# One visit a step to the attention products, and the quantiser's upper comparisons split between ScalarE and VectorE

## The diff under test

All four slices of the attention products of step n-1 are now taken in turn 6 of step n; the visit of turn 1 is gone. Of the upper eight comparisons of a chunk the first stays as it is. For the other seven VectorE no longer compares: ScalarE computes relu(2^60 x (w - bound)), which is 0 below the bound and very large above it, and VectorE takes the minimum with the step height and adds it to the sum in one instruction. There are four buffers for ScalarE's output (`over`). The turns in which the levels run are moved, in the prelude too, and three tiles are placed elsewhere. The semaphore waits of GpSimd and of `chunk_scale` go by the new counters.

```diff
@@ -71,6 +71,8 @@
 
 SBUF_AT, SBUF_END = 16512, 229344
 KEPT_AT = 90784
+YS = 4
+FAR = 2.0 ** 60
 
 
 def after(engine, semaphore, value):
@@ -96,9 +98,10 @@
     ])
     staged = put(shared, [
         ("m_st", [P, 2, 2, 2, 2, P], F32R),
+        ("wn_in", [P, HP, 2, 2 * P], F32), ("over", [P, YS, CH], F32),
         ("xt_hi", [P, 2, HT, S], F32R), ("xt_lo", [P, 2, HT, S], F32R),
-        ("wn_in", [P, HP, 2, 2 * P], F32), ("wk_in", [P, HP, 2, C], F32), ("wr_in", [P, HP, 2, 2, ROPE], F32),
-        ("wq_hi", [P, HT, 2 * P], F32R), ("wq_lo", [P, HT, 2 * P], F32R), ("wkv_lo", [P, HT, P], F32R),
+        ("wk_in", [P, HP, 2, C], F32), ("wr_in", [P, HP, 2, 2, ROPE], F32),
+        ("wq_hi", [P, HT, 2 * P], F32R),
     ])
     kept = put(KEPT_AT, [
         ("q_bias", [P, NH], F32),
@@ -107,7 +110,7 @@
         ("qb", [P, TOK], F32R),
     ])
     quant = put(kept, [
-        ("w_in", [P, 2, CH], F32), ("w_n", [P, CH], F32), ("below", [P, NEG, CH], F32), ("above", [P, 2, CH], F32),
+        ("w_in", [P, 2, CH], F32), ("w_n", [P, CH], F32), ("below", [P, NEG, CH], F32), ("bounds", [P, POS], F32),
         ("w_neg", [P, CH], F32), ("w_pos", [P, 2, CH], F32), ("w_out", [P, 2, CH], F32), ("w_max", [P, 2, CH // BLK], F32),
         ("w_safe", [P, CH // BLK], F32), ("w_rcp", [P, CH // BLK], F32), ("minus1", [P, CH], F32),
     ])
@@ -123,6 +126,7 @@
         ("wkv", [P, HT, P], F32), ("bv", [P, NH], F32),
         ("x_all", [P, NT, H], F32), ("x_norm", [P, TB, H], F32),
         ("kv_f", [P, S], F32), ("wkv_hi", [P, HT, P], F32R), ("bqc", [P, 2], F32), ("bkvc", [P, 1], F32),
+        ("wq_lo", [P, HT, 2 * P], F32R), ("wkv_lo", [P, HT, P], F32R),
         ("bqn", [P, NH], F32), ("bqr", [P, NH], F32),
         ("st1", [P, TB, 6], F32), ("mv1", [P, TB, 2], F32), ("sd1", [P, TB], F32), ("rs1", [P, TB], F32), ("eps1", [P, 1], F32), ("fence1", [P, 1], F32), ("root1", [P, 1], F32),
     ])
@@ -540,14 +544,11 @@
                     tok = bass.ds((n // PAIRS) * S, S)
                     three(bank(t), (m["qe_hi"][:, s, t * P:(t + 1) * P], m["qe_lo"][:, s, t * P:(t + 1) * P]),
                           (m["kv_hi"][:, tok], m["kv_lo"][:, tok])).then_inc(score_psum, 1)
-                    if tau == 1 and not (isinstance(n, int) and n < 2):
-                        attend(n - 2, u, 2)
-                        attend(n - 2, u, 3)
                     if not (first and tau < 4):
                         transposes(k - 4, (tau + 4) % 8)
                     if tau == 6 and not first:
-                        attend(n - 1, 1 - u, 0)
-                        attend(n - 1, 1 - u, 1)
+                        for j in range(TB):
+                            attend(n - 1, 1 - u, j)
                     if tau == 0:
                         queries(n, 1, u)
                     if tau == 3 and not (isinstance(n, int) and n < 2):
@@ -578,8 +579,6 @@
             step(NP - 1, 1, last=True)
             for tau in range(4, 8):
                 transposes(8 * (NP - 1) + tau, tau)
-            attend(NP - 2, 0, 2)
-            attend(NP - 2, 0, 3)
             turn_weights(0, 0)
             turn_weights(0, 1)
             pe.wait_ge(probt_done, 8 * NP - 1)
@@ -717,23 +716,36 @@
                                bank(5).rearrange("p (a t q) -> p a t q", a=1, t=TB)[:, :, :, 0:C],
                                ACT.Copy).then_inc(c_done, 1)
 
+            OVER_AT = ((), ()), ((1,), (2, 3)), ((4, 5), (6, 7)), ((1, 2), (3, 4))
+            B2 = B - 1
+
             def prelude(b):
                 more = b + 1 < B
                 projection_hi(b, 0)
+                if b == 1:
+                    act.wait_ge(dve_consts, 2 + POS)
+                for i in OVER_AT[b][0]:
+                    over(b // B2, i)
                 m_hi(HP * b + 2)
                 projection_hi(b, 1)
                 if more:
                     turned_x_hi(b + 1, 0)
                     turned_x_hi(b + 1, 1)
+                for i in OVER_AT[b][1]:
+                    over(b // B2, i)
                 m_hi(HP * b + 3)
                 if not more:
                     queries_hi(0, 0, 0)
+                    over(1, 5)
                 projection_hi(b, 2)
                 kv_full(b)
                 if more:
                     turned_x_hi(b + 1, 2)
                     turned_x_hi(b + 1, 3)
                     m_hi(HP * b + 4)
+                else:
+                    over(1, 6)
+                    over(1, 7)
                 c_natural(b)
                 if more:
                     m_hi(HP * b + 5)
@@ -746,6 +758,14 @@
                 if not (isinstance(j, int) and j < 2):
                     act.wait_ge(score_psum, 4 * j - 4)
                 split_hi(m["qe_hi"][:, s, :], bank(6), bias=m["bias_now"][:, u, s:s + 1]).then_inc(q_hi, 1)
+
+            def over(n, i):
+
+                act.wait_ge(scaled, 4 * n + 4)
+                if i > YS:
+                    act.wait_ge(added, POS * n + i - YS + 1)
+                act.activation(m["over"][:, i % YS, :], m["w_n"][:, :], ACT.Relu, scale=FAR,
+                               bias=m["bounds"][:, i:i + 1]).then_inc(over_done, 1)
 
             def load_root_table(root, x):
 
@@ -783,6 +803,8 @@
                 act.activation(m["o_now"][:, :], m["osum"][:, bass.ds(b * S, S)], ACT.Identity,
                                bias=m["bv_sum"][:, 0:1]).then_inc(o_now_done, 1)
 
+            OVERS_AT = {2: (1,), 3: (2,), 5: (3, 4), 6: (5, 6), 7: (7,)}
+
             def step(n, u, first=False, last=False):
                 early = isinstance(n, int) and n < 2
                 for tau in range(8):
@@ -798,6 +820,8 @@
                                    accum_out=m["rowsum"][:, u, tau:tau + 1]).then_inc(exp_done, 1)
                     if tau == (0 if early else 1):
                         queries_hi(2 * n + 1, 1, u)
+                    for i in OVERS_AT.get(tau, ()):
+                        over(n + LEAD, i)
                     if tau == 2 and last:
                         act.wait_ge(bvs_done, 1)
                         sum_of_heads(0)
@@ -892,7 +916,7 @@
                         after(pool, chunk_done, n)
                     pool.tensor_tensor(m["w_neg"][:, :], m["below"][:, i, :],
                                        m["minus1"][:, :] if i == 0 else m["w_neg"][:, :], ALU.add).then_inc(pool_step, 1)
-                pool.wait_ge(pos_done, n + 1)
+                pool.wait_ge(added, POS * n + POS)
                 pool.wait_ge(pool_step, (NEG + 1) * n + NEG)
                 pool.tensor_tensor(m["w_neg"][:, :], m["w_neg"][:, :], m["w_pos"][:, u, :], ALU.add).then_inc(pool_step, 1)
                 pool.wait_ge(pool_step, (NEG + 1) * n + NEG + 1)
@@ -902,7 +926,7 @@
                                    m["w_max"][:, u, :].unsqueeze(2).to_broadcast((P, CH // BLK, BLK)),
                                    ALU.mult).then_inc(chunk_done, 1)
 
-            pool.wait_ge(dve_consts, 3)
+            pool.wait_ge(dve_consts, 2 + POS)
             for n in range(2):
                 chunk(n, n)
             with pool.Fori(1, NCH // 2) as i:
@@ -945,7 +969,7 @@
 
             def chunk_scale(n, u):
                 dve.wait_ge(scaled, 4 * n + 3)
-                after(dve, pos_done, n)
+                after(dve, added, POS * n)
                 dve.tensor_tensor(blocks(m["w_n"][:, :]), blocks(m["w_in"][:, u, :]),
                                   m["w_rcp"][:, :].unsqueeze(2).to_broadcast((P, CH // BLK, BLK)),
                                   ALU.mult).then_inc(scaled, 1)
@@ -956,21 +980,18 @@
                 if i == 0:
                     dve.wait_ge(scaled, 4 * n + 4)
                     after(dve, chunk_done, n - 1)
-                to = m["w_pos"][:, u, :] if i == 0 else m["above"][:, i % 2, :]
-                if i in (1, 2):
-                    after(dve, pos_done, n)
-                if i >= 3:
-                    dve.wait_ge(above_done, (2 * POS - 2) * n + 2 * i - 3)
-                dve.tensor_scalar(to, m["w_n"][:, :], BOUNDS[NEG + i], STEPS[NEG + i],
-                                  ALU.is_gt, ALU.mult).then_inc(above_done, 1)
+                if i == 0:
+                    dve.tensor_scalar(m["w_pos"][:, u, :], m["w_n"][:, :], BOUNDS[NEG], STEPS[NEG],
+                                      ALU.is_gt, ALU.mult).then_inc(added, 1)
                 if i < NEG:
                     after(dve, pool_step, (NEG + 1) * (n - 1) + i + 1)
                     dve.tensor_scalar(m["below"][:, i, :], m["w_n"][:, :], BOUNDS[i], STEPS[i],
                                       ALU.is_gt, ALU.mult).then_inc(below_done, 1)
                 if i >= 1:
-                    dve.wait_ge(above_done, (2 * POS - 2) * n + 2 * i)
-                    dve.tensor_tensor(m["w_pos"][:, u, :], m["w_pos"][:, u, :], m["above"][:, i % 2, :],
-                                      ALU.add).then_inc(above_done if i < POS - 1 else pos_done, 1)
+                    dve.wait_ge(over_done, (POS - 1) * n + i)
```

(37 more changed lines are left out.)

## The program it belongs to

```python
def nf4_quant_dequant(w):
    flat = w.reshape(-1, 64)
    absmax = max(|flat|, axis=1)
    normalized = flat / where(absmax == 0, 1.0, absmax)
    bounds = (NF4_CODE[:-1] + NF4_CODE[1:]) * 0.5          # 15 bounds between 16 codes
    return (NF4_CODE[searchsorted(bounds, normalized)] * absmax).reshape(shape)

# attention: 32 heads, latent keys and values of 64, rope part of 64; x is (4, 512, 512)
q_c = h @ Wq_c.T + bq_c;   q = q_c @ Wq_up.T + bq_up       # (4, 32, 512, 192)
kv = h @ Wkv_c.T + bkv_c;  k_nope, v = up-projections of kv[..., :64];  k_rope = kv[..., 64:]
attn = softmax(q @ concat(k_nope, k_rope).T / sqrt(192))
attn_out = sum over heads of (attn @ v) @ Wo.T + bo         # the same Wo for every head

x = x + layernorm(attn_out(layernorm(x)))
gate = xn @ dq(w1).T;  up = xn @ dq(w2).T                   # xn = layernorm(x), 512 -> 1376
x = x + layernorm((silu(gate) * up) @ dq(w3).T)
```

## The kernel as it stood

| | before |
|---|---|
| median of 3 runs | 1572.94 us (1569.97 to 1576.6) |
| the profiled execution, its own time and its span | 1571.51 us, 1568.6 us |
| busy over the span: PE, DVE, ACT, POOL | 97%, 78%, 56%, 31% |
| 120 to 1160 us (attention loop), busy: PE, DVE, ACT, POOL | 1034, 959, 705, 460 us |
| one step, from its turn's score at 699.92 us to the same at 716.47 us | 16.55 us |
| of it busy, by the stretch's shares: DVE, ACT | 15.3 us, 11.2 us |
| TensorE, one score product and one set of transposes without a visit, start to start (699.92 to 701.06) | 1.14 us |
| ScalarE, one evacuation, one exponential and its read of the sum, start to start (701.93 to 703.07) | 1.14 us |
| comparison `above` (L964), comparison `below` (L968), sum `w_pos` (L972), mean of one | 373, 282, 414 ns |

### One profiled run, no edit

The page is one execution under the profiler, slowest core; times in us unless marked ns, Lnnn a source line. Parts: engine busy times, 40 slices in busy tenths (PEclk is TensorE's granted clock), DMA queues, the critical chain, the costliest instruction groups (busy, mean ns, idle before and its releaser), DMA issues.

```text
span 1568.6 us, 29882 instructions
## 1 busy us (share of the span) xinstructions
PE 1527.9 (97%) x7572; PEld 1080.9 (69%) x7572; DVE 1230.7 (78%) x3031; ACT 876.1 (56%) x1950; POOL 489.9 (31%) x598
## 2 busy tenths in 40 slices
PE   6989999999999999999999999999979999999997
PEld 5866666666666666666666666666648888888886
DVE  6989999999999999999999999999974552444413
ACT  4556676666666766666667666666633432222211
POOL 0244444444444444444444444444410000000000
PEclk9989999999999999999999999999989999999998
DMA  8732322223223223232232222322423301010000
GB/s 283 244 118 67 93 64 78 82 64 84 75 67 92 64 73 87 64 84 75 67 93 64 79 81 64 87 73 68 116 77 82 81 21 41 0 53 0 27 1 27
DMA packets 110226, 119.91 MB, mean 76 GB/s; under 512 B 36977, under 2 KB 80113, under 8 KB 110193
## 3 DMA queue, kind: packets, MB, share of 16 engines
q1 hardware_dynamic: 109904, 118.71, 26.5%
q10 hardware_dynamic: 288, 0.79, 0.1%
HBM read 97.36 MB, written 22.02 MB: 76 GB/s over the span
## 4 chain that ended last, share of the span: by engine, by line
PE 92%; DVE 5%; DMA 1%; ACT 1%; SPq 1%; issue 1%; DVEq 0%; ACTq 0%
PE banks L392 17%; PE banks L495 15%; PE banks L394 15%; PE banks L393 15%; PE banks L481 15%; PE banks L504 3%; PE banks L470 2%; PE banks L474 2%; PE banks L473 2%; PE banks L472 2%; PE banks L471 2%; PE banks L526 1%; PE banks L516 1%; DMA x_all<-x_dram 1%; DMA m_rows<-m_st 1%
## 5 line engine op out<-in xcount | busy, mean ns | idle before, releaser
L893 POOL TENSOR_TENSOR w_neg<-below,w_neg 128x256 f32<-128x256 f32 x396 | 351.2, 887 | 327.0 <-DVE below L968 321.7
L797 ACT ACTIVATE prob<-banks,negmax 128x512 f32<-128x512 f32 x512 | 355.6, 694 | 172.9 <-DVE negmax L1208 169.5
L778 ACT ACTIVATE prob_t<-banks 128x512 f32<-128x512 f32 x512 | 307.3, 601 | 165.0 <-PE banks L481 150.7
L1208 DVE TENSOR_REDUCE negmax<-banks 128x1 f32<-128x512 f32 x512 | 348.2, 680 | 8.5 <-PE banks L394 3.3
L481 PEld LDWEIGHTS banks<-ident,prob 128*128 128x128 f32 x2048 | 249.7, 140 | 112.5 <-issue 52.9
L481 PE MATMUL banks<-ident,prob 128*128 128x128 f32 x2048 | 310.4, 274 | 1.4 <-ACT prob_t L778 1.4
L495 PE MATMUL banks<-prob_t,c_now 128*64 128x512 f32 x1024 | 247.7, 605 | 0.0
L392 PE MATMUL banks<-kv_lo,qe_hi 128*128 (+1 forms) x512 | 243.5, 476 | 4.0 <-DVE qe_lo L926 4.0
L394 PE MATMUL banks<-kv_hi,qe_hi 128*128 (+1 forms) x512 | 202.3, 395 | 0.0
L393 PE MATMUL banks<-kv_hi,qe_lo 128*128 (+1 forms) x512 | 201.3, 393 | 0.0
L972 DVE TENSOR_TENSOR w_pos<-w_pos,above 128x256 f32<-128x256 f32 x462 | 191.2, 414 | 2.3
(11 more groups left out here) (123 smaller groups left out, 2204.1 us busy)
## 6 DMA issues: line engine op xcount, KB each, us to landing
m_now<-m_rows SPq DMA_DIRECT2D x64, 512.0 KB, 3.3
inv_sum<-inv_row SPq DMA_DIRECT2D x128, 128.0 KB, 3.0
w_in<-w_ffn_dram SPq DMA_DIRECT2D x66, 128.0 KB, 2.7
dq<-w_out SPq DMA_DIRECT2D x66, 128.0 KB, 2.6
m_rows<-m_st SPq DMA_DIRECT2D x16, 512.0 KB, 3.9
c_now<-c_rows SPq DMA_DIRECT2D x64, 128.0 KB, 2.5
dq_in<-dq SPq DMA_DIRECT2D x22, 256.0 KB, 2.8
wn_in<-wq_nope_dram SPq DMA_DIRECT2D x16, 256.0 KB, 3.8
```

The source lines that it names most:

```text
L778: act.activation(m["prob_t"][:, u, s, :, t * P:(t + 1) * P], bank(4 + tau % 2).rearrange("p (j q) -> p j q", j=TB), ACT.Copy).then_inc(pro ...
L797: act.activation(m["prob"][:, tau, :], bank(tau % 4), ACT.Exp, bias=m["negmax"][:, tau:tau + 1], accum_out=m["rowsum"][:, u, tau:tau + 1]) ...
L893: pool.tensor_tensor(m["w_neg"][:, :], m["below"][:, i, :], m["minus1"][:, :] if i == 0 else m["w_neg"][:, :], ALU.add).then_inc(pool_step, 1)
L1208: dve.tensor_reduce(m["negmax"][:, tau:tau + 1], bank(tau % 4), AX_X, ALU.max, negate=True).then_inc(max_done, 1)
```

## Timing with the edit

New time over old: 1.0642, so slower.

| | before | changed |
|---|---|---|
| median of 4 runs | 1571.45 us | 1673.27 us |
| ratio, 95% interval | | 1.0642 (1.061 to 1.0675) |
| busy over the span: PE, DVE, ACT, POOL | 1527.9, 1230.7, 876.1, 489.9 us | 1544.3, 1210.9, 1044.4, 453.8 us |
| share of TensorE in the chain that ended last | 92% | 29% |
| mean of one step, visit to visit, four steps from 691 us on | 16.51 us | 18.16 us |

The change is slower by 102 us. The loop accounts for it: 64 steps times 1.65 us are 106 us; about 4.6 us come back ahead of the loop.

What follows compares the result with a forecast made beforehand. TensorE was taken as the bound, busy 1034 of 1040 us in the attention loop. Net -21 us there after new waits and about -3 us ahead of it sum to -24 us: 1549 us, range 1535 to 1564.

Steps and rivals of the forecast that it cites:

- VectorE loses seven comparisons a step, off the path: Attention loop, VectorE: seven comparisons a step fewer, put off the path, with no time gain given.
- The relus sit ahead of exponentials and evacuations: Loop, ScalarE: over 1 of 2.1 us a step becomes TensorE's wait, +60 us less gains, 1605 us; slower 0.07.
- A relu costs about 0.3 us: Loop, ScalarE: seven half-tile relus at about 0.3 us each add 2.1 us to 11.2 busy of 16.55.
- One visit in place of two saves 0.33 us a step: Loop, TensorE: 2 x 2.04 - 3.75 = 0.33 us a step saved, about 20 us in all, on the path.
- The wait for `qe_lo`: First score product of the next step: TensorE's wait should vanish, up to 0.2 us a step.
- Ahead of the loop 3 us come back: Before the loop: TensorE waits 4.05 us; cheaper and earlier levels of chunk 1 give about 3 us back.

## Afterwards

### Why the prediction was wrong

**The main cause of the outcome.** The change took 1673.3 us for 1571.5 because the last sum of each chunk on VectorE waits for a relu on ScalarE that stands behind an exponential, which itself waits for VectorE's maximum. In every step VectorE went maximum, exponential and relu on ScalarE, sum, next maximum: 2.35 us from one maximum to the next, 1.33 us of it idle; over the kernel VectorE sat idle for 84 us in front of these sums. With only that one relu moved a turn earlier the kernel took 1570.5 us, a ratio of 1.0004; with no sum waiting for a relu, 1574.6 us. The loss comes from the quantiser's part alone: with the two visits of before put back it stayed at 1674.9 us.

**"VectorE loses seven comparisons a step, off the path."** This is the step that failed. The forecast counted VectorE's instructions and put the effect on the time at nothing, though VectorE was busy for 15.3 of the 16.55 us of a step. It checked neither what the new semaphore waits put in front of VectorE's maxima nor where the remaining comparisons came to stand. VectorE's busy time hardly fell (1230.7 to 1210.9 us): the comparisons taken away had cost 172 us, but the untouched comparison of the lower levels grew from 282 to 534 ns, 111 us in all. Four levels now stand in one turn, and three of their comparisons each start just as GpSimd begins the sum of the level before, and end when that sum does. The trace of the kernel before shows one comparison held in this way in the step at 700 us (0.82 us). With six of GpSimd's seven sums a chunk cut to a sixteenth of their width the comparison took 296 ns and the kernel 1592.3 us. The Trainium skill, page "GPSIMD Engine Reference", section "1. Specifications", lists GpSimd's SBUF interfaces as shared with VectorE, with contention for VectorE instructions in a 2-port perf mode or with two SBUF inputs. The trace, 0.82 us against 0.28, agrees if the comparison, which has one SBUF input, runs in such a mode; no run here shows the mode.

**"The relus sit ahead of exponentials and evacuations", the way to slower that was named.** The direction was right and the mechanism was not what made the loss. With every relu in its place but no sum waiting for it, the kernel took 1574.6 us, so the 102 us are not the relus' time on ScalarE; it was the other engine's wait for them. The time given for that case, 1605 us, was too small by 68 us; its own terms (60 us more, 24 us of gains) add up to 1609.

**A relu costs about 0.3 us.** It took 508 ns in the mean, about 0.40 us from start to start. The Trainium skill, page "ScalarE: Activation LUTs", section "Rules for kernel authors", budgets about 0.3 us per ACTIVATE and about 0.83 ns per element, by which an estimate for 256 elements is 0.51 us; the trace agrees. This miss did not decide the outcome.

**One visit in place of two saves 0.33 us a step.** This was right as a piece of TensorE's time: 3.76 us in the trace for 3.75 forecast. The wait for `qe_lo`, the low part of the queries, at the start of a step vanished too, as forecast, 0.21 us. But the saving did not reach the end. The visit in turn 1 had held TensorE's next scores back for about as long as VectorE needed for the scaling (0.33 us), the context (1.0) and the first level (0.40), which stand in front of the third maximum of a step and of the second head's `qe_lo`. With the two visits that maximum started 0.26 us after its scores were complete, with the single visit alone 1.25 us, and TensorE waited 0.62 us more in turn 4. The visit alone took 1575.95 us, ratio 1.0032. With the first level moved behind `qe_lo` as well it took 1551.3 us, about 20 us faster than the kernel before. That is about the gain the forecast had put on the visit by itself, but it took a change that the forecast did not have.

**Ahead of the loop 3 us come back.** The first score product starts 4.6 us earlier, but the wait that the forecast counted on fell by only 2.0 us (4.05 to 2.05). The other 2.6 us were gained earlier in the prelude, so that the sum came out near by luck.

**What stays open.** The changed kernel with its one relu moved is no faster than before, though it has the single visit and no level in front of `qe_lo`. The chain that ended last lies 35% on VectorE and 30% on TensorE there, as against 92% on TensorE in the kernel before. The trace shows two things in front of the late maximum of turn 7: VectorE sits idle for 1.27 us until ScalarE has made `qe_hi`, which stands behind two relus (78 us in all, 20 us in the kernel before), and then come the four levels of turn 6 with their held comparisons. Behind them stand 1.17 us in place of 0.69 between the values product and the next score product. Whether moving the two relus or spreading the levels brings the 20 us back was not tried, so the relus' own time may still cost a part of them.

### What to carry to other kernels

When work is split over two in-order engines, write down for every new wait what stands ahead of the awaited instruction on its own engine, and ask whether that waits for the waiting engine. A round trip once per step can cost its latency, whatever both engines' busy shares say; here one instruction issued a turn earlier took the whole loss away. A long TensorE pass also gives other engines time, since it holds back what TensorE asks of them next: before moving it, list what they do in that time and what that work is in front of. A saving on the bounding engine counts only if those orders still fit.

### What the runs showed of the hardware that was not expected

- A comparison of 128x256 float32 on VectorE took 0.28 us alone and 0.82 to 0.83 us when it started about 0.1 us after the start of a GpSimd sum of 0.77 us; it ended 0.14 to 0.16 us after that sum. Over the kernel its mean rose from 282 to 534 ns with no change to the instruction, and was 296 ns in the loop with GpSimd's sums cut short.
- Eight instructions of attention products in a visit took 1.94 us, sixteen in one visit 3.65 us: by these two, about 0.2 us per visit beyond the products, and 0.1 us around it.
- VectorE's minimum-and-sum with a scalar took 418 ns, the plain sum of two tiles before 414 ns: with the second operation the mean is 4 ns longer.
